# Turning the probabilities and multiplying them by V one unit later in a windowed-attention kernel

### What does this kernel compute?

```python
def attn_layer(x, Wqkv, qs, ksc, Wo):
    qkv = x @ Wqkv
    q, k, v = jnp.split(qkv, 3, -1)
    ...
    q = l2norm(q) * qs
    k = l2norm(k) * ksc
    ...
    q = q * cos * scale + rotate_half(q) * sin * scale
    k = k * cos * inv + rotate_half(k) * sin * inv
    out = local_attention(q, k, v)   # windows: softmax(q k^T * 8 + mask) v
    ...
    return out @ Wo

def ffn_layer(x, g, bln, W1, b1, W2, b2):
    ...
    hg = xn @ W1 + b1
    a, gate = jnp.split(hg, 2, -1)
    return a * jax.nn.gelu(gate, approximate=False) @ W2 + b2

for i in range(DEPTH):
    x = attn_layer(shift_tokens(x), ...) + x
    x = ffn_layer(shift_tokens(x), ...) + x
```

### Which lines change?

The probabilities of unit n-3, not n-2, are turned at the very start of step n, into bank KB instead of the first QK bank, and are copied out first of all on ScalarE. The product with V of unit n-3 follows directly on the scores of unit n-2. The turned result of unit n-3 is made in the same step, behind the turned keys and queries. On ScalarE the mask and the V copy go ahead of the kT copy, and the qT copy goes behind the oT copy; on VectorE the sums of the probabilities move to the end of the step, and the division by them to the following step. The special order of the last unit (`late`) goes away.

```diff
--- before.py
+++ after.py
@@ -515,7 +515,11 @@
             def step(n):
                 l, b, it, u, hf, j = unit_of(n)
                 m, m2, m3 = n - 1, n - 2, n - 3
-                late = u == 7 and n >= 2 * UNITS - 1
+                if 0 <= m3 < N:
+
+                    act.wait_ge(pt_done, m3 + 1)
+                    need(act, pv_done, m3)
+                    nc.scalar.activation(pT[:].rearrange("p h t -> p (h t)"), KB, ACT.Copy).then_inc(pt_copied, 1)
                 if n < N:
 
                     act.wait_ge(proj_done, n + 1)
@@ -533,15 +537,18 @@
                     need(act, pt_done, m2)
                     need(act, sum_done, m2)
                     nc.scalar.activation(pr[:], sm[:], ACT.Exp).then_inc(exp_done, 1)
-                if 0 <= m3 < N:
-
-                    it3, hf3, j3 = m3 // UNITS, m3 % UNITS // NT, m3 % NT
-                    act.wait_ge(ot_done, m3 + 1)
-                    need(act, y_half, 2 * it3 - 1 + hf3)
-                    nc.scalar.activation(oT[:, hf3 * HP:(hf3 + 1) * HP, j3 * P:(j3 + 1) * P],
-                                         OB.rearrange("p (h t) -> p h t", t=P), ACT.Copy).then_inc(ot_copied, 1)
-                if 0 <= m2 < N and not late:
-                    probabilities(m2)
+                if 0 < m < N:
+
+                    act.wait_ge(sub_done, m)
+                    first = 0 if m % NT else 2 * WIN
+                    nc.scalar.activation(SB_.rearrange("p (h k) -> p h k", k=2 * WIN),
+                                         masks[:, first:first + 2 * WIN].unsqueeze(1).broadcast_to([P, HH, 2 * WIN]),
+                                         ACT.Copy).then_inc(mask_done, 1)
+                if n < N:
+
+                    act.wait_ge(v_done, n + 1)
+                    need(act, pv_done, n - 2)
+                    nc.scalar.activation(vn[:, n % 3].rearrange("p r h d -> p (r h d)"), VB, ACT.Copy).then_inc(v_copied, 1)
                 if 0 <= m < N:
 
                     mj = m % NT
@@ -551,29 +558,19 @@
                         rows = slice(64 * r, 64 * r + 64)
                         nc.scalar.activation(kT[rows, :, r, PAD + mj * P:PAD + (mj + 1) * P],
                                              KB[rows, :].rearrange("p (h t) -> p h t", t=P), ACT.Copy).then_inc(kt_copied, 1)
+                ff(n, 1)
+                if 0 <= m3 < N:
+
+                    it3, hf3, j3 = m3 // UNITS, m3 % UNITS // NT, m3 % NT
+                    act.wait_ge(ot_done, m3 + 1)
+                    need(act, y_half, 2 * it3 - 1 + hf3)
+                    nc.scalar.activation(oT[:, hf3 * HP:(hf3 + 1) * HP, j3 * P:(j3 + 1) * P],
+                                         OB.rearrange("p (h t) -> p h t", t=P), ACT.Copy).then_inc(ot_copied, 1)
+                if 0 <= m < N:
+
                     act.wait_ge(qt_done, m + 1)
                     nc.scalar.activation(qT[:].rearrange("p h t -> p (h t)"), QK[:, 1, :], ACT.Copy).then_inc(qt_copied, 1)
-                if 0 <= m2 < N and late:
-                    probabilities(m2)
-                ff(n, 1)
-                if 0 < m < N:
-
-                    act.wait_ge(sub_done, m)
-                    first = 0 if m % NT else 2 * WIN
-                    nc.scalar.activation(SB_.rearrange("p (h k) -> p h k", k=2 * WIN),
-                                         masks[:, first:first + 2 * WIN].unsqueeze(1).broadcast_to([P, HH, 2 * WIN]),
-                                         ACT.Copy).then_inc(mask_done, 1)
                 ff(n, 2)
-                if n < N:
-
-                    act.wait_ge(v_done, n + 1)
-                    need(act, pv_done, n - 2)
-                    nc.scalar.activation(vn[:, n % 3].rearrange("p r h d -> p (r h d)"), VB, ACT.Copy).then_inc(v_copied, 1)
-
-            def probabilities(m2):
-                act.wait_ge(pt_done, m2 + 1)
-                need(act, pv_done, m2)
-                nc.scalar.activation(pT[:].rearrange("p h t -> p (h t)"), QK[:, 0, :], ACT.Copy).then_inc(pt_copied, 1)
 
             def gelu(f, c, bank):
                 m = FCH[c]
@@ -737,17 +734,9 @@
             dve.wait_ge(zeroed, 10)
             dve.wait_ge(params_in, 16 * DEPTH * (3 + 2 * NF))
 
-            def sums(m2):
-                dve.wait_ge(exp_done, m2 + 1)
-                nc.vector.tensor_reduce(lsum[:], pr[:], AX.X, ALU.add).then_inc(sum_done, 1)
-                dve.wait_ge(sum_done, m2 + 1)
-                need(dve, o_done, m2)
-                nc.vector.reciprocal(rl[:], lsum[:]).then_inc(rl_done, 1)
-
             def step(n):
                 l, b, it, u, hf, j = unit_of(n)
-                m2 = n - 2
-                late = u == 7 and n >= 2 * UNITS - 1
+                m2, m3 = n - 2, n - 3
                 ff(n, 0)
                 if 0 <= m2 < N:
 
@@ -764,8 +753,13 @@
                     dve.wait_ge(sq_done, n + 1)
                     need(dve, clamp_done, n)
                     nc.vector.tensor_reduce(ss[:], sq, AX.X, ALU.add).then_inc(red_done, 1)
-                if 0 <= m2 < N and not late:
-                    sums(m2)
+                if 0 <= m3 < N:
+
+                    dve.wait_ge(pv_done, m3 + 1)
+                    dve.wait_ge(rl_done, m3 + 1)
+                    need(dve, ot_done, m3)
+                    nc.vector.tensor_tensor(on[:], OB.rearrange("p (h d) -> p h d", d=D),
+                                            rl[:].unsqueeze(2).broadcast_to([P, HH, D]), ALU.mult).then_inc(o_done, 1)
                 ff(n, 1)
                 if n < N:
 
@@ -790,11 +780,11 @@
                 ff(n, 2)
                 if 0 <= m2 < N:
 
-                    dve.wait_ge(pv_done, m2 + 1)
-                    dve.wait_ge(rl_done, m2 + 1)
-                    need(dve, ot_done, m2)
-                    nc.vector.tensor_tensor(on[:], OB.rearrange("p (h d) -> p h d", d=D),
-                                            rl[:].unsqueeze(2).broadcast_to([P, HH, D]), ALU.mult).then_inc(o_done, 1)
+                    dve.wait_ge(exp_done, m2 + 1)
+                    nc.vector.tensor_reduce(lsum[:], pr[:], AX.X, ALU.add).then_inc(sum_done, 1)
+                    dve.wait_ge(sum_done, m2 + 1)
+                    need(dve, o_done, m2)
+                    nc.vector.reciprocal(rl[:], lsum[:]).then_inc(rl_done, 1)
                 if n < N:
 
                     dve.wait_ge(rn_done, n + 1)
@@ -1065,7 +1055,13 @@
             def step(n):
                 l, b, it, u, hf, j = unit_of(n)
                 m, m2, m3 = n - 1, n - 2, n - 3
-                late = u == 7 and n >= 2 * UNITS - 1
+                if 0 <= m3 < N:
+
+                    pe.wait_ge(exp_done, m3 + 1)
+                    pe.wait_ge(kt_copied, 2 * min(m2 + 1, N))
+                    for h in range(HP):
+                        last = turn(KB[:, h * P:(h + 1) * P], pr[:, 2 * h:2 * h + 2, :].rearrange("p h d -> p (h d)"))
+                    last.then_inc(pt_done, 1)
                 if n < N:
 
                     if b == 0 and j == 0:
@@ -1075,12 +1071,12 @@
                     need(pe, raw_done, n)
                     need(pe, sq_done, n)
                     need(pe, qt_copied, n - 1)
-                    need(pe, pt_copied, n - 2)
                     at = PAD + j * P
                     for i in range(2):
                         last = nc.tensor.matmul(QK[:, i, :], stream[:, batch(b, at, P)],
                                                 wqkv[:, i * INNER + hf * 512:i * INNER + hf * 512 + 512], start=True, stop=True)
                     last.then_inc(proj_done, 1)
+                ff(n, 3)
                 if 0 <= m2 < N:
 
                     if m2 == 0:
@@ -1097,13 +1093,18 @@
                                                     qT[:, h, 32 * w:32 * w + 32], kT[:, h, :, key:key + 2 * WIN],
                                                     start=False, stop=True, tile_position=(0, 32 * w), skip_group_check=True)
                     last.then_inc(s_done, 1)
-                ff(n, 3)
                 if 0 <= m3 < N:
 
-                    pe.wait_ge(o_done, m3 + 1)
+                    pe.wait_ge(pt_copied, m3 + 1)
+                    pe.wait_ge(vwin_in[m3 % 2], landed(m3))
+                    need(pe, ot_copied, m3)
                     for h in range(HP):
-                        last = turn(OB[:, h * P:(h + 1) * P], on[:, 2 * h:2 * h + 2, :].rearrange("p h d -> p (h d)"))
-                    last.then_inc(ot_done, 1)
+                        for w in range(NW):
+                            v = vB if w % 2 else vA
+                            last = nc.tensor.matmul(OB[32 * w:32 * w + 32, h * P:(h + 1) * P].rearrange("p (r d) -> p r d", r=2),
+                                                    pT[:, h, 32 * w:32 * w + 32], v[:, 2 * (m3 % NT) + w // 2, :, h],
+                                                    start=True, stop=True, tile_position=(0, 32 * w))
+                    last.then_inc(pv_done, 1)
                 if n < N:
 
                     need(pe, v_copied, n)
@@ -1111,42 +1112,26 @@
```

(34 more changed lines are left out.)

### What does the profiler show before the change?

How to read it: one execution, slowest core, us unless ns; L and a number is a source line. 1 busy time by engine, 2 the same in 40 slices (tenths; PEclk the granted TensorE clock), 3 DMA queues, 4 the chain that set the end, 5 groups by cost and what they waited for, 6 DMA issues and landing times.

```text
span 4367.7 us, 104611 instructions
## 1 busy us (share of the span) xinstructions
PE 3983.9 (91%) x38924; PEld 2262.2 (52%) x38924; DVE 3544.8 (81%) x4816; ACT 2926.6 (67%) x4793; POOL 2276.2 (52%) x1241
## 2 busy tenths in 40 slices
PE   6888769999999999999999999999999999999995
PEld 3444435555555555555555555555555555555553
DVE  5666668888888888888888888888888888888885
ACT  3445457777767777777777767777676777777773
POOL 1000056556556656565665665665565665556562
PEclk9999989999999999999999999999999999999997
DMA  2000012222222222222222222222222222222221
GB/s 61 6 2 5 0 35 57 53 55 55 68 63 54 56 54 55 74 57 56 55 53 62 68 58 53 56 54 70 64 55 54 55 54 74 56 55 55 54 54 36
DMA packets 282819, 224.92 MB, mean 51 GB/s; under 512 B 68342, under 2 KB 275828, under 8 KB 282356
## 3 DMA queue, kind: packets, MB, share of 16 engines
q1 hardware_dynamic: 282356, 218.70, 19.8%
HBM read 21.33 MB, written 2.10 MB: 5 GB/s over the span
## 4 chain that ended last, share of the span: by engine, by line
PE 62%; issue 20%; ACT 13%; DVE 2%; POOL 1%; SPq 1%; DMA 0%; ACTq 0%; POOLq 0%; DVEq 0%
PE banks L1081 14%; PE banks L902 13%; PE banks L1096 8%; PE banks L1160 8%; PE banks L1139 6%; PE banks L1111 5%; PE banks L1166 3%; ACT fg L583 2%; ACT kT L552 2%; ACT qT L555 1%; ACT L535 1%; ACT L583 1%; PE banks L1209 1%; PE banks L1213 1%; ACT pr L535 1%
## 5 line engine op out<-in xcount | busy, mean ns | idle before, releaser
L404 POOL TENSOR_TENSOR heads_qk<-heads_qk,tab 128x1024 f32<-128x1024 f32 x384 | 904.4, 2355 | 1222.0 <-ACT heads_qk L524 1221.9
L415 POOL TENSOR_TENSOR rn<-cl,neghalf 128x16 f32<-128x16 f32 x384 | 1177.1, 3065 | 32.0 <-POOL cl L412 0.2
L524 ACT ACTIVATE heads_qk<-banks 128x1024 f32<-128x1024 f32 x384 | 393.7, 1025 | 725.5 <-PE banks L1081 721.2
L1081 PE MATMUL banks<-wqkv,stream 128*128 128x512 f32 x1536 | 762.9, 620 | 8.0 <-ACT qT L555 6.2
L755 DVE TENSOR_REDUCE mx<-banks 128x8 f32<-128x512 f32 x384 | 265.0, 690 | 428.5 <-PE banks L1096 428.5
L1139 PE MATMUL banks<-qv,pT 128*32 128x128 f32 x6144 | 412.5, 276 | 91.8 <-ACT pT L576 91.8
L766 DVE TENSOR_REDUCE ss<-heads_qk 128x16 f32<-128x1024 f32 x384 | 464.5, 1210 | 33.6 <-ACT heads_qk L527 33.6
L803 DVE TENSOR_TENSOR qkr<-heads_qk,rn 128x1024 f32<-128x1024 f32 x384 | 477.8, 1244 | 5.6 <-POOL rn L415 5.6
L1096 PEld LDWEIGHTS banks<-kT,qT 128*32 128x32 f32 x12288 | 322.0, 112 | 307.8 <-issue 306.1
L786 DVE TENSOR_TENSOR heads_qk<-heads_qk 128x1024 f32<-128x1024 f32 x384 | 468.5, 1220 | 13.8 <-POOL heads_qk L404 2.3
L775 DVE TENSOR_TENSOR heads_qk<-heads_qk,tab 128x1024 f32<-128x1024 f32 x384 | 466.6, 1215 | 0.5 <-issue 0.5
(11 more groups left out here) (135 smaller groups left out, 6845.3 us busy)
## 6 DMA issues: line engine op xcount, KB each, us to landing
p_vwin<-vn SPq DMA_DIRECT2D x1536, 64.0 KB, 2.1
qv<-vn SPq DMA_DIRECT2D x768, 64.0 KB, 2.1
qv<-vn SPq DMA_DIRECT2D x1344, 32.0 KB, 1.9
wqkv<-in_L_ffn_Wqkv_dram SPq DMA_DIRECT2D x12, 768.0 KB, 5.1
wo<-in_L_ffn_Wo_dram SPq DMA_DIRECT2D x6, 512.0 KB, 4.3
xin<-in_L_attn_x_dram SPq DMA_DIRECT2D x8, 256.0 KB, 2.8
w<-in_L_ffn_W_dram SPq DMA_DIRECT2D x6, 341.0 KB, 3.6
out_dram<-y SPq DMA_DIRECT2D x4, 256.0 KB, 2.3
```

What stands on the lines that cost most here:

```text
L404: pool.tensor_tensor(qs_.rearrange("p (a h) d -> p a h d", a=2), raw.rearrange("p (a h) d -> p a h d", a=2), tab[:, l % 2, 2 * j + 1, :].r ...
L415: pool.tensor_tensor(rn[:], cl[:], neghalf[:], ALU.pow).then_inc(rn_done, 1)
L1081: last = nc.tensor.matmul(QK[:, i, :], stream[:, batch(b, at, P)], wqkv[:, i * INNER + hf * 512:i * INNER + hf * 512 + 512], start=True, s ...
```

### What were the times without the change?

| | |
|---|---|
| median of three | 4376.83 us |
| profiled execution, its own time | 4369.52 us |
| span of the profiled execution | 4367.7 us |
| mean granted TensorE clock | 0.975 of full speed |
| TensorE busy | 3983.9 us, 91% |
| VectorE busy | 3544.8 us, 81% |
| ScalarE busy | 2926.6 us, 67% |
| GpSimd busy | 2276.2 us, 52% |
| chain that ended last | PE 62%, issue 20%, ACT 13%, DVE 2% |

### What was expected?

The prediction took TensorE to set the pace in the layers (busy 948.83 of 1000 us). Its terms, -135 - 37 + 71 + 15 = -86 us, gave 4291 us, predicted as 4290, range 4190 to 4385.

### Faster or slower?

The edit saved 2.4% of the run time.

The changed kernel takes 4271.4 us (median of 4 runs, 4268.45 to 4278.46) against 4376.98 us measured beside it for the kernel before (4370.53 to 4388.12). The ratio is 0.9759, 95% interval 0.9735 to 0.9782. That is 2.4% faster, 105.6 us by the medians. The profiled execution has a span of 4269.0 us.

A forecast was written before the change was run, and what follows sets the result against it.

The forecast's parts named there:

- The waits for ScalarE: TensorE's waits for the copied probabilities (25.4 us of 1000) and the exponential (10.5) vanish in the layers: 135 us gained.
- The borders: Product directly behind scores removes one narrow/full change per unit, 0.19 us, in about half the units: 37 us gained.
- The copy of the queries: Next projection waits for the later qT copy on ScalarE, 0.49 us on three units of each eight: 71 us lost.
- The division in the same step: The turned result waits for a division made in the same step: about 15 us lost.

### Why was the prediction right, and where it was not?

The forecast was 4290 us, in a range of 4190 to 4385, and faster; measured were 4271.4 us. Direction and size are right. Several terms of the sum were wrong and made up for each other, so that it came within 19 us is luck.

The eight units of a sequence are called positions 0 to 7 below, as their feed-forward work differs; a full unit is one in which TensorE never waits in either kernel (positions 1 and 3), narrow matmuls are the 32-column ones of the scores and of the product with V.

**What made the kernel faster.** TensorE's own row of work became shorter in units in which it never waited. Such a unit went from 9.45 to 8.98 us, the product from 1.01 to 0.87 and 16 transposes from 2.07 to 1.75 us. Two borders of the four between narrow and full matmuls in each unit are gone, and that is shown: with the product put back apart from the scores, and all else as changed, these units take 9.32 us and the kernel 4325.19 us instead of 4271.4. The other part is the later turning of the probabilities, and it is needed as much: with the probabilities turned in their own unit again and the product still beside the scores the kernel took 4369.68 us, ratio 0.9995, nothing gained at all. The two halves do not simply add up. With the product one unit later in every case, the later turning without the neighbourhood of scores and product gains 48 us, the neighbourhood without the later turning nothing beyond the noise, both together 105 us. Apart from that, the units at position 7, behind the gelus, are 0.7 us shorter, 48 x 0.7 = 34 us; they are as short with either half undone, so this belongs to what all three kernels share, a product one unit later and the new order of the rest, and was not split further. Where the clock does not fall, positions 0, 1 and 3 together give 1.42 us a sequence or 68 us, and all eight positions by their medians 2.43 us or 117 us. Another 7.5 us are waits for new layers' weights from memory, at position 2, which came five times and took 8.4 us in all before, and 0.9 us after; that these too belong to the change is not shown.

**The waits for ScalarE, forecast at 135 us.** The forecast counted TensorE's two listed waits, for the copied probabilities (25.4 us of 1000) and for the exponential (10.5), as won in full. They did go. But the first, 2.0 us in each sequence, was at the end of position 7, and waits for the copied keys (7.4 us of 1000) and queries came in its place, so it gave 0.7 us. The second, 0.8 us in each sequence, was at position 5, and a wait of 0.5 us for the divided result came there: where the clock did not fall that unit went from 8.67 to 8.40 us. What the late exponential cost besides is in no list of waits: in full units it came just in time for the matmul and too late for its weights to be loaded under the one ahead, 0.18 us in every such unit, counted as busy. The two short waits were the wrong measure of it. Nor does the readiness of the exponential need the later turning once the product stands ahead of these transposes: with the probabilities turned in their own unit, but behind the product, 16 transposes took 1.75 us as well. The cost there was on ScalarE, one copy more (0.60 us) ahead of the copy of the queries, for which the next projection waited 28.4 us of 1000 for 10.8.

**The borders, forecast at 37 us.** The forecast took one change between narrow and full matmuls less per unit, at 0.19 us, in half of the units. The mechanism was right, the size was not. The penalty on a full pair behind narrow matmuls is 0.19 us, as read. Left out was that the second narrow group costs 0.14 us less behind the first. Put apart again, the two groups cost 0.30 to 0.34 us more in six of eight units, 95 us. Against the kernel before it is 0.28 us in a full unit, 0.14 on the product and 0.14 on the four transposes that stood directly behind the scores, since a full pair with the penalty is there before and after. The Trainium skill, page "TensorEngine Tiling (Array Packing)", section "Key Properties", says that a change of the tiling mode drains TensorE; the trace agrees in that a pair of borders costs 0.33 us here, and does not show what fills that time.

**The copy of the queries, forecast to cost 71 us.** The forecast had the next projection wait 0.49 us longer in three of eight units for this copy, which now comes last in ScalarE's row. With that copy put ahead of that of the result again the kernel took 4280.7 us, no less. In full units ScalarE is ready in time either way, and in the lighter ones the copies that it then delays (the squares at position 4, the result at position 2) cost as much as it gains. The forecast saw only the one consumer of the row's end. The division in the same step, forecast at 15 us, shows as a wait of 6.1 us in 1000, some 23 us of the layers' 3750.

**What was not in the forecast: the clock.** The granted clock fell to 1.2 GHz at position 5 in 37 of 48 sequences after the change and in 15 before, which makes the unit 10.04 us long instead of 8.40. The falls need the 1.08 us that TensorE idles at position 4 for one ScalarE operation, the squares of the norm: with that wait filled by a matmul that nobody reads, the kernel took 4207.96 us and no unit at position 5 was long. So the changed kernel pays 37 x 1.64 = 61 us. The kernel before paid too, 15 times at position 5 and 7 times at position 0, behind its wait for the copied probabilities; filling the first alone moved the falls to the second, 23 times, and left it at 4374.85 us. With the wait filled in both kernels they are 4374.85 - 4207.96 = 167 us apart; without these 23 x 1.64 = 38 us the change is worth about 129 us where the clock does not fall at all. Why a wait that both kernels have brings the clock down more often in the changed one stays open. The length of the wait does not decide it: it is 1.03 us before and 1.08 after, and with the product apart from the scores it is 1.08 us too and 16 units were long. The experiments show only that the falls come through that wait, and that the kernel before has two places for it.

### What carries over to other kernels?

Look at what TensorE's row costs in a stretch without any wait, piece by piece, before counting waits: narrow and full matmuls cost time at each border, and an operand that is just in time for the matmul is too late for its weight load. When an order is changed on one engine, check what the freed engine's row ends in, since a half of the change can be worth nothing without the other. And an idle time of a microsecond ahead of TensorE can cost more in clock than in waiting; a useless matmul in it is a cheap test, and it only tells when no other such wait is left.

### What did the runs show of the hardware?

- Idle times of about 1.1 us (position 4) and up to 2.0 us (position 7) preceded falls of the granted clock from 2.4 to 1.2 GHz that cost 1.64 us each at position 5. They did not bring one each time: with the same 1.08 us, 37 of 48 units were long in the changed kernel and 16 with the product apart from the scores. With 0.23 us of idle time at position 4, none was. The eight one-column matmuls (1.05 us) were there in all of these kernels.
- Filling one of two such waits in the kernel before moved the falls to the other: position 0 was long in 23 sequences instead of 7, and the time did not change.
- A pair of borders between 32-column and 128-column float32 matmuls cost 0.33 us: 0.14 on the narrow group and 0.19 on the full pair behind it.
- Four float32 transposes take 0.44 us, 0.58 directly behind narrow matmuls, and about 0.62 when their input comes too late for the weight load. The Trainium skill, page "TensorE: Matmul & The Clock Gate", section "Step-by-step: what each phase is for", says that weight loads are pulled ahead of matmuls in flight; the trace agrees where the input was ready (the load began 0.59 us before the matmuls ahead ended) and shows what is lost where it was not.
